# A third PSUM place for gathered source rows, scatter sums moved into the bank of the second-layer sums, row picks half a step later

## What was changed

Three things are moved. The results of `gather_rows` get a third PSUM bank (5), one for each of up to three tiles of a half, so each waits only for the pick of the tile that last held its bank. Bank 5 had held the scatter sums; they now lie in bank 4, taking turns with the second-layer sums and the own sums there, with new waits in place of the old ones: `own_sums` now comes in five parts instead of four, two of them (halves 5 and 6) behind `add_windows` of VectorE. VectorE no longer picks the first tile of a half at the end of the same half: all tiles of half k-1 are picked in half k, two before `keep_hot` and the third after the sums, and one reduction takes all of them. ScalarE makes the one-hots of half k+1 ahead of the copy of the products of half k. TensorE does `products` and `hidden` of half 0 before the second layer of the super-block before.

```diff
-        ps_g = [ps_all[:, b * BANK:b * BANK + AR * C] for b in (3, 6)]
+        ps_g = [ps_all[:, b * BANK:b * BANK + AR * C] for b in (3, 6, 5)]
-        def ps_window(b, bank=5):
+        def ps_window(b, bank=4):
+OWN_OF = ((0, (0,)), (0, (1,)), (0, (2, 3)), (1, (0, 1)), (1, (2, 3)))
...
 # ScalarE, in emit
-                        if k == 4 and not is_first(i, par):
-                            keep_turned(sup - 1, 1 - buf)
+                        if k > 0 and k + 1 < HPS and not is_last(i):
+                            src_hots(rnd, i + par, 1 - par, 2 * i + par + 1, k + 1)
                         keep_products(sup, k)
...
-                        if not is_last(i) and k + 1 < HPS:
-                            src_hots(rnd, i + par, 1 - par, 2 * i + par + 1, k + 1)
+                        if k == 2 and not is_first(i, par):
+                            keep_turned(sup - 1, 1 - buf)
+                        if not is_last(i) and k == 0:
+                            src_hots(rnd, i + par, 1 - par, 2 * i + par + 1, 1)
...
 # TensorE, in gather_rows
-                    wait_pos(pe, s_picked, count - 1)
+                        pe.wait_ge(s_picked, pe_count(rnd, s, slot_free(rnd, k, j)) + 1)
...
 # TensorE, in emit
-                        if k == 0 and not is_first(i, par):
-                            aggregate(sup - 1)
-                        if k == 7 and not is_first(i, par):
-                            scatter(rnd, sup - 1, 1 - buf, 1)
                         products(sup, buf, k)
-                        if k == 5 and not is_first(i, par):
-                            scatter(rnd, sup - 1, 1 - buf, 0)
+                        if rnd == 0 and not is_last(i):
+                            hidden(rnd, i + par, 1 - par, sup + 1, k)
+                        if not is_first(i, par):
+                            if k == 0:
+                                pe.wait_ge(s_super, sup)
+                                own_sums(rnd, sup - 1, 1 - buf, 3)
+                                aggregate(sup - 1)
+                            if k == 2:
+                                pe.wait_ge(s_agg_sb, sup)
+                                own_sums(rnd, sup - 1, 1 - buf, 4)
+                                turn(sup - 1)
+                        if k in (4, 5):
+                            if k == 4:
+                                wait_pos(pe, s_agg_t, sup)
+                            elif not is_first(i, par):
+                                pe.wait_ge(s_add, (sup - 1) * BPS + 2)
+                            own_sums(rnd, sup, buf, k - 4)
+                        if k in (4, 5) and not is_first(i, par):
+                            scatter(rnd, sup - 1, 1 - buf, k - 4)
+                        if k == 6:
+                            if not is_first(i, par):
+                                pe.wait_ge(s_add, sup * BPS)
+                            own_sums(rnd, sup, buf, 2)
                         if not is_last(i):
...
+                            gather_rows(rnd, s + 1, k)
...
 # VectorE, in emit (k > 0)
-                                keep_rows(rnd, 1 - par, s + 1, 1 - buf, early(rnd, k - 1), EARLY)
-                                pick_rows(rnd, 1 - par, s + 1, late(rnd, k - 1), LATE)
+                                pick_rows(rnd, s + 1, k - 1, (0, 1))
...
+                        keep_hot(k)
+                        if not is_first(i, par):
+                            if k in (1, 3):
+                                keep_own(rnd, sup - 1, 1 - buf, 3 + k // 2)
+                            if k in (5, 6):
+                                add_windows(rnd, s - 1, sup - 1, k - 5)
+                        if k in (5, 6, 7):
+                            keep_own(rnd, sup, buf, k - 5)
+                        if k > 0:
+                            if not is_last(i):
+                                pick_rows(rnd, s + 1, k - 1, (2,))
+                                keep_rows(rnd, s + 1, 1 - buf, k - 1)
...
-                            if k >= 6:
-                                add_windows(rnd, s - 1, sup - 1, k - 6)
-                        if not is_last(i):
-                            pick_rows(rnd, 1 - par, s + 1, early(rnd, k), EARLY)
```

More of the change, by code:

```diff
@@ L36 @@
 LEAD = 3
-LATE, EARLY = 0, 2
+OWN_OF = ((0, (0,)), (0, (1,)), (0, (2, 3)), (1, (0, 1)), (1, (2, 3)))
 PE_PAIRS = 7
@@ L115, in pe_count, with slot_free @@
         return pe_total(rnd) + (s - 1) * sum(BY_PE[rnd]) + n
-    def pe_slot(rnd, par, n):
-        return ((par + 1) * sum(BY_PE[rnd]) + n) % 2
+    def slot_free(rnd, k, j):
+        back = 1 if BY_PE[rnd][k - 1] > j else 2
+        return sum(BY_PE[rnd][:k - back]) + j if k >= back else sum(BY_PE[rnd][:k - back]) - sum(BY_PE[rnd]) + j
     table2 = nc.dram_tensor("h_rows", [N, C], F32, kind="Internal").ap()
@@ L231, in gnn_program @@
         ps_h = ps_all[:, 2 * BANK:3 * BANK]
-        ps_g = [ps_all[:, b * BANK:b * BANK + AR * C] for b in (3, 6)]
+        ps_g = [ps_all[:, b * BANK:b * BANK + AR * C] for b in (3, 6, 5)]
         ps_agg = ps_all[:, 4 * BANK:5 * BANK]
-        ps_own = [ps_agg[0:GROUP, TPB * WIN + u * CA * TQ:TPB * WIN + (u + 1) * CA * TQ] for u in range(2)]
+        ps_own = [ps_agg[0:GROUP, lo:lo + len(blocks) * CA * TQ].rearrange("g (u w) -> g u w", u=len(blocks))
+                  for _, blocks in OWN_OF for lo in (TPB * WIN if len(blocks) == 2 else 2 * SPAN,)]
         ps_mix = ps_all[:, 7 * BANK:8 * BANK]
@@ L684, in hidden, with gather_rows @@
                           start=True, stop=True).then_inc(s_h, 1)
-            def gather_rows(rnd, par, s, k):
+            def gather_rows(rnd, s, k):
                 for j, (n, _, _) in enumerate(pe_tiles(rnd, k)):
-                    count, slot = pe_count(rnd, s, n), pe_slot(rnd, par, n)
-                    pe.wait_ge(s_src_hot, count + 1)
-                    wait_pos(pe, s_picked, count - 1)
+                    pe.wait_ge(s_src_hot, pe_count(rnd, s, n) + 1)
+                    if isinstance(s, int) and s == 1 and slot_free(rnd, k, j) < 0:
+                        wait_pos(pe, s_picked, pe_total(rnd))
+                    else:
+                        pe.wait_ge(s_picked, pe_count(rnd, s, slot_free(rnd, k, j)) + 1)
                     for kb in range(KB):
                         for m in range(PARTS):
-                            last = pe.matmul(ps_g[slot], src_hot[0:KP, k % 2, kb, j * P:(j + 1) * P], parts[0:KP, m, kb, :],
+                            last = pe.matmul(ps_g[j], src_hot[0:KP, k % 2, kb, j * P:(j + 1) * P], parts[0:KP, m, kb, :],
                                              start=(kb == 0 and m == 0), stop=(kb == KB - 1 and m == PARTS - 1))
@@ L708, in products, with own_sums @@
                 last.then_inc(s_p, 1)
-            def own_sums(rnd, sup, buf, j, pair, at_end=False):
+            def own_sums(rnd, sup, buf, n):
+                j, blocks = OWN_OF[n]
                 ca = CA if rnd == 0 else C
                 pe.wait_ge(s_hot_sb, sup * HPS + (j + 1) * STEPS_OF)
[L714 to L724, removed]
+                wait_pos(pe, s_own_cut, len(OWN_OF) * sup + n)
+                for u, b in enumerate(blocks):
+                    last = pe.matmul(ps_own[n][:, u, 0:TQ * ca], hot_sb[:, j, b].rearrange("p t n -> p (t n)"),
                                      xg[:, buf].rearrange("p (j t b) c -> p j b t c", j=TSETS, b=BPS)[:, j, b, :, 0:ca],
@@ L731, in aggregate @@
                 pe.wait_ge(s_pev, (sup + 1) * HPS)
-                pe.wait_ge(s_super, sup + 1)
                 for i in range(C):
@@ L739, in turn @@
             def turn(sup):
-                pe.wait_ge(s_agg_sb, sup + 1)
-                pe.wait_ge(s_own_cut, 4 * (sup + 1))
                 for j in range(TSETS):
@@ L746, in turn, with scatter @@
                 last.then_inc(s_turn, 1)
-            def scatter(rnd, sup, buf, pair, bank=5):
+            def scatter(rnd, sup, buf, pair, bank=4):
                 rows_out = CNT + 1 if rnd == 0 else 2 * C
@@ L752, in scatter @@
                     pe.wait_ge(s_agg_t, sup + 1)
-                    pe.wait_ge(s_sums, 4 * (sup + 1))
+                    pe.wait_ge(s_sums, len(OWN_OF) * (sup + 1))
                     pe.wait_ge(s_place, sup + 1)
-                wait_pos(pe, s_add, sup * BPS + (2 * pair if bank == 5 else 0))
+                wait_pos(pe, s_add, sup * BPS + (2 * pair if bank == 4 else 0))
                 for b in (2 * pair, 2 * pair + 1):
@@ L791, in emit @@
+                        if k in (4, 5) and not is_first(i, par):
[4 more added lines that the diff above has]
+                            own_sums(rnd, sup, buf, 2)
                         if not is_last(i):
-                            if rnd == 0:
-                                hidden(rnd, i + par, 1 - par, sup + 1, k)
@@ L826, in _ @@
                 last_sup, (last_buf, _) = rnd * NSUP + NSUP - 1, ring(rnd, PAIRS, 0)
-                own_sums(rnd, last_sup, last_buf, 1, 0, at_end=True)
```

(58 more changed lines are left out.)

## The program it belongs to

```python
w = relu(edgefeats @ fnet_w1 + fnet_b1) @ fnet_w2 + fnet_b2
W = w.reshape(-1, 16, 16)                        # one 16x16 matrix per edge
deg = segment_sum(ones, edge_dst, n_nodes)
for _ in range(2):
    xj = hx[edge_src]                            # gather of source rows
    m = einsum('ei,eio->eo', xj, W)
    agg = segment_sum(m, edge_dst, n_nodes) / max(deg, 1)
    hx = gru_cell(agg, hx, ...)
x = layernorm(x + hx)
```

## Baseline

| what | value |
|---|---|
| profiled execution, its time | 5435.53 us |
| its span | 5433.7 us |
| busy share: TensorE matmul / weight load | 91% / 79% |
| busy share: VectorE / ScalarE / GpSimd | 78% / 59% / 72% |
| gather matmuls (L694) | 3488.2 us of TensorE, 17280 of them |
| picks (L1099) | 1170.6 us of VectorE, 2160 of 569 ns; VectorE idle before them 467.8 us, 396.0 of it ended by TensorE's L694 |
| products (L704) | 616.2 us; idle before them 186.2 us, 185.7 of it ended by VectorE's spread (L1051) |
| second layer (L735) | 242.2 us; idle before it 70.8 us |
| adding a window (L1128) | 295 ns each, 384 listed; VectorE idle before them 213.8 us |
| indirect gathers (L485) | two groups, 2075 of 950 ns and 2027 of 944 ns on GpSimd |
| chain that ended last | TensorE 52%, issue 21%, VectorE 13% and its queue 7%, DMA 3%, GpSimd 2% |

### Profiler output for the unedited kernel

One profiled execution on the slowest core, in us unless ns is written; L12 is line 12 of the kernel. 1 busy time (PEld: TensorE's weight loads), 2 busy tenths in 40 slices (PEclk: granted clock), 3 DMA queues, 4 the chain that ended last, 5 costly groups with the idle time before them and its releaser, 6 DMA issues.

```text
span 5433.7 us, 118363 instructions
## 1 busy us (share of the span) xinstructions
PE 4920.8 (91%) x37624; PEld 4304.2 (79%) x37625; DVE 4254.8 (78%) x7530; ACT 3197.4 (59%) x5332; POOL 3901.1 (72%) x4120
## 2 busy tenths in 40 slices
PE   4999999999999999999868999999999999999996
PEld 3888888888888878888647888888888888888883
DVE  6877787778777878777647888888888888888884
ACT  3566666666666656666435656666666556666662
POOL 7577777777777777777647777777777777777772
PEclk9999999999999999999879999999999999999997
DMA  3212122121212121212111121221221211212210
GB/s 88 57 42 59 43 58 57 44 55 46 59 42 59 42 59 42 59 42 59 32 44 42 43 50 36 49 50 36 49 49 36 49 44 42 49 36 49 50 30 14
DMA packets 196162, 256.25 MB, mean 47 GB/s; under 512 B 98650, under 2 KB 164653, under 8 KB 182513
## 3 DMA queue, kind: packets, MB, share of 16 engines
q1 hardware_dynamic: 54185, 207.89, 11.2%
q0 software_dynamic: 131264, 33.87, 8.1%
q10 hardware_dynamic: 10076, 6.47, 0.5%
HBM read 192.98 MB, written 54.95 MB: 46 GB/s over the span
## 4 chain that ended last, share of the span: by engine, by line
PE 52%; issue 21%; DVE 13%; DVEq 7%; DMA 3%; POOL 2%; ACT 0%; SPq 0%; ACTq 0%; POOLq 0%
PE ps_all L694 37%; PE ps_all L704 6%; DVE shared L1099 4%; PE ps_all L683 4%; DVEq L1123 3%; DVE xg L1108 3%; POOL xg L485 2%; DVE shared L1070 2%; DMA ef<-in_ef_t 2%; PE ps_all L758 2%; DVE fan L1051 2%; PE ps_all L735 1%; PE ps_all L724 1%; DVE ps_all L1039 1%; DVEq L1180 1%
## 5 line engine op out<-in xcount | busy, mean ns | idle before, releaser
L694 PE MATMUL ps_all<-parts,src_hot 125*128 125x400 f32 x17280 | 3488.2, 356 | 104.6 <-DVE shared L1099 80.4
L694 PEld LDWEIGHTS ps_all<-parts,src_hot 125*128 125x128 f32 x17280 | 3169.6, 191 | 294.6 <-issue 190.7
L485 POOL DMA_INDIRECT xg<-in_x,idx x2075 | 1972.3, 950 | 725.5 <-issue 592.3
L485 POOL DMA_INDIRECT xg<-h_rows,idx x2027 | 1914.3, 944 | 643.4 <-issue 581.6
L582 ACT ACTIVATE src_hot<-keys,neg_key 128x384 fp32r<-128x384 int16 (+1 forms) x3072 | 1573.0, 586 | 9.3 <-issue 5.6
L1099 DVE TENSOR_TENSOR shared<-ps_all,at_hot 128x400 f32<-128x400 f32 x2160 | 1170.6, 569 | 467.8 <-PE ps_all L694 396.0
L1051 DVE TENSOR_TENSOR fan<-xg,ps_all 128x1280 f32<-128x1280 f32 x784 | 1159.3, 1479 | 351.5 <-issue 265.8
L555 ACT COPY shared<-ps_all 128x320 f32<-128x320 f32 x784 | 337.0, 430 | 1535.6 <-PE ps_all L704 1528.7
L586 ACT ACTIVATE src_hot<-src_hot 128x1536 fp32r<-128x1536 f32 (+1 forms) x768 | 1081.4, 1408 | 70.4
L1108 DVE TENSOR_REDUCE xg<-shared 128x16 f32<-128x400 f32 (+1 forms) x1392 | 1105.2, 794 | 0.0
L704 PE MATMUL ps_all<-fan,h_sb 128*32 128x160 f32 x12544 | 616.2, 312 | 186.2 <-DVE fan L1051 185.7
(11 more groups left out here) (125 smaller groups left out, 1450.5 us busy)
## 6 DMA issues: line engine op xcount, KB each, us to landing
keys<-key_d SPq DMA_DIRECT2D x96, 736.0 KB, 5.7
h_d<-h_sb SPq DMA_DIRECT2D x49, 1056.0 KB
h_sb<-h_d SPq DMA_DIRECT2D x49, 1056.0 KB
xg<-in_x,idx POOLq DMA_INDIRECT x2075, 2.4
xg<-h_rows,idx POOLq DMA_INDIRECT x2027, 2.4
ef<-in_ef_t SPq DMA_DIRECT2D x49, 420.0 KB, 4.2
idx<-in_src_tiles SPq DMA_DIRECT2D x98, 32.0 KB
acc_all<-in_dst_rows ACTq DMA_DIRECT2D x1, 1568.0 KB
```

What stands on the lines that cost most here:

```text
L485: pool.indirect_dma_start(out=xg[:, buf, at, 0:C], out_offset=None, in_=rows_of, in_offset=bass.IndirectOffsetOnAxis(ap=idx[:, buf, at:at ...
L694: last = pe.matmul(ps_g[slot], src_hot[0:KP, k % 2, kb, j * P:(j + 1) * P], parts[0:KP, m, kb, :], start=(kb == 0 and m == 0), stop=(kb == ...
```

## On the chip

The kernel now needs 2.6% more time.

The changed kernel took 5576.4 us (median of 8 runs), the kernel before 5437.1 us beside it: ratio 1.0261, 95% interval 1.0248 to 1.0274. It is slower by 139 us where 89 us less was forecast. The profiled execution of after has a span of 5576.7 us.

What follows compares the result with a forecast made beforehand. The prediction expected GpSimd's gathers by DMA to become the limit, its waits bounding the gain at 107 + 50 = 157 us (5286 us); 60% of that, about 95 us, gave 5348 us, range 5280 to 5450 us.

Steps and rivals of the forecast that it cites:

- The change takes away what TensorE and VectorE do to each other at the picks: At the picks: a gather no longer needs the same half's pick, and a spread no longer stands behind it; no separate size.
- TensorE's busy time contains waits between the gather matmuls: TensorE looks like the limit, 1703 of 1800 us and 1955 of 2100 us busy, but that contains waits between gather matmuls.
- the 95 us forecast: Whole kernel: expected gain after new waits and uneven halves, about 95 us, which gives 5348 us.
- the 60% of the bound: Whole kernel: share expected of the 157 us bound on the gain, given the new waits and the uneven halves.
- VectorE stands idle before its picks: VectorE, before the picks: it stands idle there, offered as a sign beside TensorE's waits; no size given.
- GpSimd becomes the limit: Most halves: TensorE and VectorE can run faster than GpSimd, so gathers by DMA limit; GpSimd occupied 1727.3 and 2058.2 us.
- its waits bound the gain at 5286 us: GpSimd's waits for products, 2.2 and 1.0 us per super-block, times 49 each: at most 157 us gain, 5286 us.
- The own sums wait 1 us each at halves 5 and 6: Halves 5 and 6: own sums wait for a pick, two window sums, issue gaps and an own cut, 1 us each.
- the strongest way to a slower kernel: Halves 5 and 6: own sums wait 2 us each, TensorE passes it on; about +100 us, 5540 us; slower 0.14.

Runs made afterwards that it cites:

- the fastest: Changed kernel with second layer back ahead of products of half 0, and own sums and scatter moved behind the gather matmuls: 5363.4 us, ratio 0.9864.

## Afterwards

### Why the prediction was wrong

The main cause is a part of the change that the prediction gave no term: TensorE does products and `hidden` of half 0 before the second layer of the super-block before, not after it. With only that put back the changed kernel took 5364.8 us instead of 5576.4, and with only that done to the kernel before it took 5759.2 us instead of 5438.1. Two waits stand at the borders between super-blocks. At every second border VectorE ends a pass of its loop (4.09 us without an instruction at one of them) and has to spread before the products of half 0 can start: 55.0 us of TensorE's time in 1800 us of round 0. At the other borders of round 0 `hidden` waits for the load of edge features, which is issued only once VectorE is through: 40.8 us. In the kernel before, TensorE had work of its own of 2.4 us to do in that time, the second layer. In the changed kernel this work lies behind the waits, where VectorE and ScalarE wait for TensorE in turn (3.17 and 7.96 us at a border of the first kind).

About half of the cost is not idle time. After its stand at the border TensorE runs at the lower of its two clocks, 1.2 instead of 2.4 GHz: the granted clock was 0.60 over 4 us there, products took 1.13 us instead of 0.75, and the second layer up to 3.87 us instead of 2.40. Between the changed kernel and the one with the order put back, TensorE's idle time differs by 101 us and its busy time by 114 us for the same matmuls; by the mean granted clocks it spent 502 us and 257 us at the lower level. At half the speed, 245 us more there cost up to about 122 us (an estimate), which is near those 114. The Trainium skill, "TensorE: Matmul & The Clock Gate", section "HAM oscillation — how this bites in real kernels", describes a kernel whose waits between tiles throttle TensorE so that every next tile starts slow; the rows here agree, with the 363 ns against 307 ns of a second-layer matmul.

Point by point:

- *The change takes away what TensorE and VectorE do to each other at the picks; work is hardly less, and the only new cost is about 1 us each at two halves.* This is the step that failed: the sum of gains and costs put the new order of TensorE's work at half 0 at nothing, and that order cost 212 us. The place could be seen in the kernel before. Of TensorE's idle time in round 0, 97 us in 1800, 45 us lay before the products, 27 before `hidden` and 20 before the second layer: nearly all of it at the border, which the diff rewrote. In round 1 it was 46 us before the products and 40 before the second layer of 146 us in 2100, beside 60 us for picks.
- *TensorE's busy time contains waits between the gather matmuls, and they go away with the change.* Right: idle before the gather matmuls fell from 104.6 to 16.6 us and their busy time from 3488.2 to 3370.3 us. Not all of the second figure is waits, since in the kernel before these matmuls also met the lower clock behind a border (24 of them took 6.28 us instead of 4.73). With the order put back the rest of the change makes the kernel 73 us faster than before (5364.8 against 5438.1 us), which is inside the predicted range of 5280 to 5450 us. That this is near the 95 us forecast is partly luck, since the 60% of the bound behind it was not worked out from rows.
- *VectorE stands idle before its picks.* True (396 us ended by gather matmuls), but no measure of a gain: in the changed kernel this idle time rose to 675 us.
- *GpSimd becomes the limit, and its waits bound the gain at 5286 us.* No run went below the bound (the fastest took 5363.4 us), but GpSimd was not the limit of the kernel as changed: its wait for the products in round 0 rose from 72.9 us in 33.5 super-blocks to 144.3 us in 32. It became the limit only with the order put back, where it waited 21.6 us in 2100 us of round 1 and VectorE's spread waited 184.5 us for its gathers.
- *The own sums wait 1 us each at halves 5 and 6; the strongest way to a slower kernel is 2 us each.* The wait was about half of that: together 1.1 us per super-block in round 0 (36.0 / 32, one wait in each) and 0.8 in round 1 (32.1 / 40). And it was not the cause: with the own sums moved behind the gather matmuls it nearly vanished (94.9 to 2.6 us over the execution), the wait before the products grew from 281.4 to 373.0 us, and the kernel took 5568.7 us, 8 us less. The way to the other side was named with the wrong mechanism.

What stays open: how much of the cost at the border comes from VectorE's stand at the end of its loop and how much from the late load of edge features. No run takes one of them away alone; the rows give 55.0 and 40.8 us of waits in 1800 us of round 0.

### What to carry to other kernels

Before you move work on the busiest engine, find the places where that engine stands, and see what runs just ahead of them: work that needs nothing new belongs before the wait, not behind it. Read the waits of the engine that sets the time; here VectorE's 396 us of idle time before its picks were no measure of the gain. Give every part of a diff a term of its own, a mere change of order too. And expect a stand of TensorE at the border of a loop to cost twice, once as idle time and once as slower matmuls after it, as it did here (101 and 114 us).

### What the hardware showed that was not expected

- The clock's part of a 212 us difference was as large as the idle part (busy +114 us, idle +101 us), although the mean granted clock differs only by 0.955 against 0.976.
- VectorE stands 3.9 us on average at the end of each pass of its loop, every second border (62.9 us in 16 times in round 0 of the changed kernel), with nothing that the profile shows it to wait for. The Trainium skill, "Runtime: NRT & Kernel Launch", section "Instruction fetch mechanics", says that a taken branch out of the fetched pages stalls the sequencer until the target is loaded. The place agrees with that: at the border without the loop's branch VectorE stood 0.44 us. So do the DMA records of the changed kernel: in each of the 22 stands of round 0 the instruction queue q14 moved two packets of 8 KB, and in each of the 22 of round 1 one packet, where the stands were shorter (70.6 us in 20 times). From 1547.8 to 1552 us, the stand shown with the result, the line of that queue is `q14 instruction: 2, 0.02, 1.3%`, which is 2 packets and 0.02 MB. The rows do not say which engine the packets are for, and no run takes the branch away, so this cause is supported and not shown.
- A wait can be taken away almost in full and give almost nothing (8 us): 92 us less before the own sums became 92 us more before the products.
